# A decoder layer pair: half of a short convolution moved to TensorE as products with diagonals, and the last feed-forward by token tiles

### What does this kernel compute?

```python
# first stage: for each of two directions (the second has its own weights and runs backwards)
x, z = split(in_proj_w @ layernorm(x).T)                 # 512 channels x 256 tokens each
x = silu(causal_conv(x, conv_w, taps=4) + conv_b)        # each channel on its own
x_dbl = x_proj_w @ x                                     # 64 rank rows, 16 of B, 16 of C
delta = softplus(dt_w @ x_dbl[:64] + dt_b)
h = exp(delta * A) * h + delta * B * x                   # scan over tokens, 16 states a channel
y = (sum_n C_n * h_n + D * x) * silu(z)
...
# last stage
P = x @ U1                                               # 256 -> 64
H = gelu(P @ V1 + b1)                                    # 64 -> 1024
x = x + H @ U2 @ V2 + b2                                 # 1024 -> 64 -> 256
```

### What was edited?

Chunks 2 and 3 of the convolution are taken from PSUM into a padded tile by a copy of ScalarE, and TensorE multiplies them by four diagonals of tap weights, shifted by 0 to 3 tokens, for both directions: 16 products, all placed before the first x_proj. The bias goes into SiLU. VectorE keeps chunks 0 and 1. GpSimd builds the diagonals. Both x_proj now stand one behind the other, ahead of all delta products, in two banks, and VectorE saves both. The idle products around the input projection change (26 instead of 22 at the start, 2 new ones just ahead of it, the ones between tap steps gone). In the last feed-forward each token tile has its own banks; the bias is first laid into the hidden banks by a bf16 product of three rows a chunk (b1 split into three bf16 parts by GpSimd) with a chunk selector, so that one GELU takes four chunks of a tile; copies, sum and output go by tile. The idle products ahead of it go from 16 + 2 to 6.

```diff
+CONV_PE = 2
+        before_scan = carve(state_region, (("tap_diag", (P, 2 * CONV_PE * TAPS, P)), ("xz_pad", (P, CONV_PE, ROW))))
+        CONV = [BK[0], BK[1], BK[7], BK[4]]
+        XDBL = [BK[6], BK[2]]
-        H_CHUNKS = [i // 2 + FF // P // 2 * (i % 2) for i in range(FF // P)]
-        H_BANKS = [BK[i] for i in (0, 1, 3, 4, 5, 6, 7, 0)]
+        H_BANKS = [[BK[0], BK[1]], [BK[6], BK[7]]]
...
@@ GpSimd
+            for d in range(2):
+                for i in range(CONV_PE):
+                    at, taps = (d * CONV_PE + i) * TAPS, C_CONVW + TAPS * (CH - CONV_PE + i)
+                    pool.tensor_tensor(tap_diag[:, at:at + TAPS, :], ident.unsqueeze(1).broadcast_to([P, TAPS, P]),
+                                       cols[:, d, taps:taps + TAPS].unsqueeze(2).broadcast_to([P, TAPS, P]), ALU.mult).then_inc(s["diag_ready"], 1)
...
@@ ScalarE
+                else:
+                    act.wait_ge(s["conv_mm"], d * CONV_PE + i + 1)
+                    act.activation(xc[d][:, c, :], CONV[d * CONV_PE + i][:, 0:SEQ], ACT.Silu,
+                                   bias=cols[:, d, C_CONVB + c:C_CONVB + c + 1]).then_inc(s["xc_ready"], 1)
...
             for c in range(CH):
                 act.wait_ge(s["inproj_mm"], c + 1)
-                conv_first(0, c)
-                conv_first(1, c)
-            for c in range(CH):
-                conv_silu(0, c)
-            act.wait_ge(s["xproj_mm"], 1)
-            act.activation(xdbl[0:XD, 0, :], BK[6][0:XD, 0:SEQ], ACT.Copy).then_inc(s["xdbl_saved"], 1)
-            for c in range(CH):
-                conv_silu(1, c)
+                if c < CH - CONV_PE:
+                    conv_first(0, c)
+                    conv_first(1, c)
+                else:
+                    i = c - (CH - CONV_PE)
+                    if i == 0:
+                        act.wait_ge(s["consts"], 6)
+                    act.activation(xz_pad[:, i, PAD:PAD + SEQ], xpad[c][:, PAD:PAD + SEQ], ACT.Copy).then_inc(s["xz_saved"], 1)
+            for d in range(2):
+                for c in range(CH):
+                    conv_silu(d, c)
...
+            act.wait_ge(s["b1_turned"], 1)
+            act.activation(b1_rows[:, :], BK[5][0:96, 0:P], ACT.Copy).then_inc(s["b1_saved"], 1)
...
             turned(4)
-            act.wait_ge(s["p5_mm"], 1)
-            act.activation(p5_t[:, :], BK[2][:, 0:SEQ], ACT.Copy).then_inc(s["p5_saved"], 1)
-            for i, m in enumerate(H_CHUNKS):
-                act.wait_ge(s["h_mm"], i + 1)
-                act.activation(h_sb[:, m, :], H_BANKS[i][:, 0:SEQ], ACT.Gelu_apprx_tanh,
-                               bias=col("b1", m)).then_inc(s["gelu"], 1)
-            act.wait_ge(s["qt_mm"], 1)
-            act.activation(qt5[:, :], BK[2][:, SEQ:2 * SEQ], ACT.Copy).then_inc(s["qt_saved"], 1)
+            for t in range(T):
+                act.wait_ge(s["p5_mm"], t + 1)
+                act.activation(p5_t[:, t * P:(t + 1) * P], BK[2 + t][:, 0:P], ACT.Copy).then_inc(s["p5_saved"], 1)
+            for t in range(T):
+                for j in range(2):
+                    act.wait_ge(s["h_mm"], 2 * t + j + 1)
+                    act.activation(h_sb[:, 4 * j:4 * j + 4, t * P:(t + 1) * P], H_BANKS[t][j].rearrange("p (m k) -> p m k", m=4),
+                                   ACT.Gelu_apprx_tanh).then_inc(s["gelu"], 1)
@@ TensorE
-            keep_warm(22, BK[6])
+            keep_warm(26, BK[6])
...
+            keep_warm(2, BK[0])
             pe.wait_ge(s["in_x_in"], 16)
...
             for m in range(CH):
-                if m == 2:
-                    pe.wait_ge(s["conv_first"], 2)
                 for c in range(2):
                     last = pe.matmul(xpad[m][:, PAD:PAD + SEQ], in_x[:, c, m * P:(m + 1) * P], norm_t[:, c, :], start=c == 0, stop=c == 1)
                 last.then_inc(s["inproj_mm"], 1)
-            for sums, n in ((1, 6), (2, 6), (3, 6)):
-                pe.wait_ge(s["conv_sum"], sums)
-                keep_warm(n, BK[6])
+            for d in range(2):
+                for i in range(CONV_PE):
+                    pe.wait_ge(s["xz_saved"], i + 1)
+                    pe.wait_ge(s["diag_ready"], d * CONV_PE + i + 1)
+                    for k in range(TAPS):
+                        at = PAD * 2 - k if d else k
+                        last = pe.matmul(CONV[d * CONV_PE + i][:, 0:SEQ], tap_diag[:, (d * CONV_PE + i) * TAPS + k, :], xz_pad[:, i, at:at + SEQ],
+                                         start=k == 0, stop=k == TAPS - 1)
+                    last.then_inc(s["conv_mm"], 1)
...
             x_proj(0)
+            pe.wait_ge(s["proj_in_1"], 32)
+            x_proj(1)
             pe.wait_ge(s["xdbl_saved"], 1)
             dt_products(0)
+            pe.wait_ge(s["xdbl_saved"], 2)
+            dt_products(1)
             b_turned(0)
-            for sums in (5, 7):
-                pe.wait_ge(s["conv_sum"], sums)
-                keep_warm(4, BK[6])
-            pe.wait_ge(s["proj_in_1"], 32)
-            x_proj(1)
-            pe.wait_ge(s["xdbl_saved"], 2)
-            pe.wait_ge(s["conv_sum"], 2 * CH)
-            dt_products(1)
...
-            keep_warm(16, BK[4])
+            def b1_laid(t):
+                for j in range(2):
+                    pe.matmul(H_BANKS[t][j], b1_rows[:, :], chunk_of[:, 4 * j:4 * j + 4].unsqueeze(2).broadcast_to([96, 4, P]),
+                              start=True, stop=False, skip_group_check=True)
+            def down(t):
+                for c in range(2):
+                    last = pe.matmul(BK[2 + t][:, 0:P], u1[:, c, :], x_t[:, c, t * P:(t + 1) * P], start=c == 0, stop=c == 1)
+                last.then_inc(s["p5_mm"], 1)
+            def hidden(t):
+                pe.wait_ge(s["p5_saved"], t + 1)
+                for i in range(4):
+                    for j in range(2):
+                        last = pe.matmul(H_BANKS[t][j][:, i * P:(i + 1) * P], v1w[j * LR:(j + 1) * LR, i * P:(i + 1) * P], p5_t[j * LR:(j + 1) * LR, t * P:(t + 1) * P],
+                                         start=False, stop=True, skip_group_check=True)
+                        if i == 3:
+                            last.then_inc(s["h_mm"], 1)
+            def gathered(t):
+                for m in range(FF // P):
+                    if m % 4 == 0:
+                        pe.wait_ge(s["gelu"], 2 * t + m // 4 + 1)
+                    at = m % 2 * LR
+                    last = pe.matmul(BK[2 + t][at:at + LR, P:2 * P], u2[:, m, :], h_sb[:, m, t * P:(t + 1) * P], start=m < 2, stop=m >= FF // P - 2)
+                last.then_inc(s["qt_mm"], 1)
+            def up(t):
+                pe.wait_ge(s["qt_saved"], t + 1)
+                pe.matmul(BK[4 + t][:, 0:DM], qt5[:, t * P:(t + 1) * P], v2w[:, :], start=True, stop=True).then_inc(s["y_mm"], 1)
+            pe.wait_ge(s["b1_saved"], 1)
+            for t in range(T):
+                b1_laid(t)
+            keep_warm(6, BK[4])
             turn(4)
-            keep_warm(2, BK[2])
...
             for t in range(T):
                 tile_turned(4, t)
+                down(t)
+            for t in range(T):
+                hidden(t)
+            gathered(0)
+            up(0)
+            gathered(1)
+            up(1)
@@ VectorE
             conv(0, 0, 0)
-            conv(0, 2, 1)
-            conv(1, 0, 2)
-            conv(1, 2, 3)
+            conv(1, 0, 1)
             for k in range(DBUF):
                 strip(0, k)
-            bt_saved(0)
-            dve.wait_ge(s["xproj_mm"], 2)
-            dve.tensor_copy(xdbl[0:XD, 1, :], BK[6][0:XD, 0:SEQ]).then_inc(s["xdbl_saved"], 1)
+            for d in range(2):
+                dve.wait_ge(s["xproj_mm"], d + 1)
+                dve.tensor_copy(xdbl[0:XD, d, :], XDBL[d][0:XD, 0:SEQ]).then_inc(s["xdbl_saved"], 1)
             for h in range(2):
                 soft_times_x(h)
+            bt_saved(0)
...
+            def gathered(t):
+                dve.wait_ge(s["qt_mm"], t + 1)
+                dve.tensor_copy(qt5[:, t * P:(t + 1) * P], BK[2 + t][:, P:2 * P]).then_inc(s["qt_saved"], 1)
+            gathered(0)
             dve.wait_ge(s["x_biased"], 4)
-            for t in range(T):
-                add(t)
+            add(0)
+            gathered(1)
+            add(1)
```

More of the change, by code:

```diff
@@ L151 @@
 SEMAPHORES = """x_in head_in in_x_in in_z_in proj_in_0 proj_in_1 context_in layers_in rows_in mask_in
-    c_first_0 c_first_1 c_first_2 c_second_0 c_second_1 c_second_2 c_stored out_stored
+    c_rows_0 c_rows_1 c_rows_2 c_stored out_stored b1_split b1_turned b1_saved
     consts pads diag_ready a_exped a_ready
     m_moments m_var m_rstd m_normed m_turned norm_t_saved
-    inproj_mm z_mm z_saved conv_first conv_step conv_sum xc_ready xproj_mm xdbl_saved
+    inproj_mm z_mm z_saved conv_first conv_step conv_sum xz_saved conv_mm xc_ready xproj_mm xdbl_saved
     bt_mm bt_saved du_turned du_t_saved dt_mm delta_ready du_ready strip
@@ L215, in decoder_kernel @@
```

(88 more changed lines are left out.)

### What did one profiled run look like?

The page is one execution under the profiler, slowest core; times in us unless marked ns, Lnnn a source line. Parts: engine busy times, 40 slices in busy tenths (PEclk is TensorE's granted clock), DMA queues, the critical chain, the costliest instruction groups (busy, mean ns, idle before and its releaser), DMA issues.

```text
span 211.1 us, 3445 instructions; the slowest of 8 cores (208.3 to 211.1 us)
## 1 busy us (share of the span) xinstructions
PE 187.6 (89%) x1263; PEld 143.1 (68%) x1263; DVE 150.0 (71%) x237; ACT 135.9 (64%) x326; POOL 106.8 (51%) x107
## 2 busy tenths in 40 slices
PE   8577997999897999999999998899889899879783
PEld 5365664897796888897887775666565678446551
DVE  3259459999989599999999647963795535683501
ACT  3383689994799999999959224254486233675061
POOL 1500049999999759999999902300233020080310
PEclk9889999999999699999999999999999999999998
DMA  5480299999330003000000000000000000000001
GB/s 121 97 234 0 43 253 301 358 339 317 119 108 5 0 0 118 36 0 3 0 0 3 0 0 0 2 3 0 0 3 2 0 0 3 0 0 0 3 0 50
DMA packets 2802, 13.30 MB, mean 63 GB/s; under 512 B 330, under 2 KB 994, under 8 KB 2530
## 3 DMA queue, kind: packets, MB, share of 16 engines
q1 hardware_dynamic: 2786, 13.09, 20.6%
HBM read 12.80 MB, written 0.29 MB: 62 GB/s over the span
## 4 chain that ended last, share of the span: by engine, by line
PE 38%; POOL 21%; DVE 14%; ACT 13%; issue 9%; DMA 3%; SPq 0%; DVEq 0%; POOLq 0%; ACTq 0%
POOL ro_region L432 13%; POOL inject L420 6%; DMA inproj_sb<-inproj_dram 3%; ACT soft_region L616 3%; PE ps L1191 3%; PE ps L971 2%; PE ps L952 2%; DVE xc_region L1395 2%; PE ps L842 2%; PE ps L1261 2%; ACT delta_region L672 2%; PE ps L1308 2%; PE ps L1053 2%; PE ps L826 2%; DVE x_sb L1535 2%
## 5 line engine op out<-in xcount | busy, mean ns | idle before, releaser
L432 POOL TENSOR_TENSOR ro_region<-state,b_region 128x1024 f32<-128x1024 f32 x20 | 47.2, 2372 | 1.8 <-PE ps L971 1.4
L616 ACT ACTIVATE soft_region<-delta_region,a_neg 128x255 f32<-128x255 f32 x96 | 40.5, 500 | 0.7 <-DVE soft_region L1401 0.7
L1439 DVE TENSOR_TENSOR_SCAN state<-soft_region,ps 128x1024 f32<-128x1024 f32 x16 | 36.0, 2274 | 2.6 <-issue 1.5
L952 PE MATMUL ps<-head_sb,inject 128*128 128x128 f32 x256 | 34.4, 277 | 2.6 <-DVE state L1439 2.0
L971 PE MATMUL ps<-head_sb,ro_region 128*128 128x128 f32 x256 | 34.4, 279 | 0.2 <-POOL ro_region L432 0.2
L952 PEld LDWEIGHTS ps<-head_sb,inject 128*128 128x128 f32 x256 | 29.0, 142 | 7.7 <-issue 4.9
L971 PEld LDWEIGHTS ps<-head_sb,ro_region 128*128 128x128 f32 x256 | 29.3, 144 | 3.2 <-issue 1.7
L420 POOL TENSOR_SCALAR inject<-inproj_sb,bt 128x512 f32<-128x512 f32 x34 | 23.1, 692 | 0.1
L1439 DVE TENSOR_TENSOR_SCAN soft_region<-soft_region,ps 128x1024 f32<-128x1024 f32 x8 | 18.1, 2264 | 1.4 <-ACT b_region L616 1.4
L1439 DVE TENSOR_TENSOR_SCAN state<-b_region,ps 128x1024 f32<-128x1024 f32 (+1 forms) x9 | 18.4, 2039 | 0.8 <-PE ps L952 0.7
L547 ACT ACTIVATE inject<-inproj_sb,bt 128x512 f32<-128x512 f32 x28 | 18.6, 715 | 0.0
(11 more groups left out here) (266 smaller groups left out, 347.9 us busy)
## 6 DMA issues: line engine op xcount, KB each, us to landing
layers_sb<-layers_dram SPq DMA_DIRECT2D x1, 4072.0 KB, 30.1
context_sb<-context_dram SPq DMA_DIRECT2D x1, 2517.0 KB, 18.8
b_region<-c_scratch SPq DMA_DIRECT2D x2, 768.0 KB, 7.7
inproj_sb<-inproj_dram SPq DMA_DIRECT2D x2, 512.0 KB, 6.2
b_region<-c_scratch SPq DMA_DIRECT2D x2, 512.0 KB, 6.2
proj_sb<-proj_dram SPq DMA_DIRECT2D x2, 256.0 KB, 4.3
b_region<-c_scratch SPq DMA_DIRECT2D x2, 256.0 KB, 4.6
rows<-rows_dram SPq DMA_DIRECT2D x1, 512.0 KB, 30.7
```

Source lines behind the costliest of these rows:

```text
L432: pool.tensor_tensor(chunks(readout[:, step % RO, :]), chunks(state[step % HBUF]), c_rows[:, n:n + 1, :].broadcast_to([P, CH, SEQ]), ALU.m ...
L616: last = act.activation(chunks(decay[step % DBUF])[:, c, lo:hi], chunks(delta[d])[:, c, lo:hi], ACT.Exp, scale=a_neg[:, d, at:at + 1])
L952: last = pe.transpose(INJECT[step % 2][:, c * SEQ + t * P:c * SEQ + (t + 1) * P], inject[:, step % INJ, t * DIN + c * P:t * DIN + (c + 1) ...
L1439: dve.tensor_tensor_scan(state[step % HBUF][:, lo:hi][:, way], decay[step % DBUF][:, lo:hi][:, way], INJECT[step % 2][:, lo:hi][:, way], 0 ...
```

### How fast was the old version?

| | us |
|---|---|
| time, median of 3 runs | 214.79 (213.13 to 214.99) |
| the profiled execution's own time | 213.14 |
| its span on the slowest core (all cores 208.3 to 211.1) | 211.1 |
| TensorE / VectorE / ScalarE / GpSimd busy | 187.6 / 150.0 / 135.9 / 106.8 |
| 24 tap steps of VectorE, busy | 9.6 |
| 22 + 18 + 8 idle products of TensorE in the first 40 us, busy | 8.0 |
| context load, 2,517 KB, from issue to landing | 18.8 |
| GpSimd's read-out products in the scan (L432), busy | 56.6 |

### What did the forecast say?

VectorE was taken to bound the kernel ahead of the scan, TensorE after the change. Front about 0 and tail -1.9 us summed to -2 us, on 214.8 median and 213.1 lowest run: 212.5 us, range 210.2 to 215.0.

### What happened to the run time?

Slower: a run takes 7.6% more time than it did.

| | before | after |
|---|---|---|
| time, median of 4 runs | 214.21 us (213.13 to 214.99) | 229.59 us (229.19 to 231.09) |
| ratio | | 1.076, 95% interval 1.070 to 1.083 |
| mean granted clock of the cores, profiled execution | 0.974 to 0.992 | 0.856 to 0.863 |
| TensorE busy, slowest core | 187.6 us of 211.1 | 212.9 us of 227.8 |
| share of the chain that ended last: TensorE / GpSimd | 38% / 21% | 82% / 0% |

The account below looks back on a forecast made before the run.

Parts of the forecast that it names:

- If the warming keeps the clock at 2.4 GHz, 1.9 us come back.: Input projection: extra warming products shorten the idle time ahead; full clock, given 60%, returns 1.9 us.
- The list of ways to slower: Strongest slower case: cold input projection, context 2.8 us later, clock drop in the tail costing 1.5 us; 216.5 us.
- 16 diagonal products, 7.2 us, alone 0.5 to 1 us worse in front; the late context takes the early start back.: Before the scan: TensorE becomes the limit, 14.9 us against 13.8; VectorE's context wait leaves front -1 to +2, likeliest 0.
- The forecast's own price of 0.47 us for one: Convolution on TensorE: one product's time, taken from the x_proj row, four in 1.89 us.
- where 1.1 had been counted: Context load, issued after x_proj(0) is saved: issue moves from 20.4 to 21.5 us, or 23.2 at the low clock.
- Tail: -1.9 us.: Last feed-forward: fewer, wider GELUs, earlier start, less work behind the last tile and a smaller copy save 1.9 us.
- the 0.6 us that the forecast gave one GELU of 512 columns: Last feed-forward: four GELUs at an estimated 0.6 us take 2.4 us, where eight took 3.04.
- where 0.4 had been counted: Last feed-forward: down and hidden products by tile start the GELUs 0.4 us earlier.
- The term that failed is the last one: Last tile of the feed-forward: one output product and one addition less, 0.4 + 0.4 us, smaller copy 0.1.
- the 212.5: Whole kernel: predicted time in us, from -2 us on 214.8 median and 213.1 in the lowest run.

### Why the prediction failed

The main cause of the 15 us: the change took away a wait in the middle of the input projection and warmed TensorE ahead of it, so that the projection's 8 products (16 instructions in the trace, on full 128 x 128 weights) run without a pause at 2.4 GHz on all cores, with more behind them. The granted clock then fell to 0.81 near 13 us and stayed there until about 172 us. Below, a pair of neighbouring cores "fell" when both had a mean clock under 0.9 over the execution. With that one wait put back, and nothing else, TensorE paused for 0.31 us in the projection; the changed kernel took 214.9 and 213.6 us on two chips and no pair of cores fell in 20 executions, while unchanged it took 229.6 us on the second of these chips and 229.6 in the first measurement, and 24 of 28 pairs fell. The kernel before, given only the warming and an unbroken projection, took 229.4 us, and 14 of 24 pairs fell. The step of the prediction that failed is that its sum has no term for the removed wait: it counts the way to full clock as a gain of 1.9 us and nothing against it.

- **"If the warming keeps the clock at 2.4 GHz, 1.9 us come back."** The warming did what was hoped: on the slowest core the projection took 3.72 us instead of 5.41. The size was that of one core, for two of the eight cores of the kernel before ran the projection at full clock already (1.99 + 1.99 us, with the pause). With the warming alone the kernel before took a median of 212.8 us instead of 214.5 (ratio 0.995, 0.991 to 0.999), and the scan began 0.9 us earlier on the median core. What failed is the rest of this step: it treats the clock as a thing of two levels, in which more density can only help, and the removed wait as free. The list of ways to slower knew a cold projection, a late context and a cold tail (216.5 us together), and no level of 0.81. A lower level of this kind is what the Trainium skill describes on its page "TensorE: Matmul & The Clock Gate", under "Seeing it yourself", as a peak-current limiter that takes a die to 13/16 of the clock once a third core of that die runs dense products. The runs agree on the level (0.81; the 16 diagonal products take 8.46 us against 7.07, a ratio of 1.20). The page also says that operands of all zeros do not set the limiter off, and the runs nearly agree: with zeros through the projection and the 16 products behind it, which leaves the first stage's data out of the result, 1 of 64 pairs fell instead of 24 of 28. They differ on its reach: the page says that the whole die goes down, and here cores 0 and 1 had 0.859 and 0.855 while cores 2 and 3 of the same die had 0.975 and 0.991.

- **How 0.81 becomes 15 us.** This was not in the sum at all. Before, the chain of waits through the scan (31 to 120 us) ran through GpSimd for 43 us and through TensorE for 13, but TensorE was close behind: 58.3 us busy of the 60 from 60 to 120 us. At 0.81 TensorE is busy for all 60 and gets through 390 instructions instead of 425, and the chain of waits of the whole kernel is TensorE's for 82% instead of 38%. The scan's output was gated at 132.4 us on the slowest core instead of 120.1, and until the second half of the attention with eight heads another 5 us came on top. An engine with 3% of idle time has no room for a clock 19% lower.

- **"16 diagonal products, 7.2 us, alone 0.5 to 1 us worse in front; the late context takes the early start back."** The mechanism held where the clock stayed up: 7.07 us for the 16 products. The forecast's own price of 0.47 us for one makes 7.5 us of them and not 7.2, so that the size came out this close is in part luck. With the pause restored, the stretch from the projection's end to the scan's first step was 0.5 us longer than before (17.7 against 17.2 us on the median core), as forecast, and the scan began at a median of 30.67 us over the eight cores, 30.61 before. The issue of the context, behind the first x_proj, moved by 2.5 us (median) where 1.1 had been counted. VectorE waited for it 2.1 to 3.2 us in the scan (on the other chip two cores of eight only 0.2), and its statistics began at 43.9 us (median) instead of 41.7. The warming alone had the scan's first step at 29.7 and no such wait on six cores of eight. So the convolution on TensorE costs about what the warming gives: 214.9 us with both and the new tail, 212.8 with the warming alone, on one chip. That it is the context's wait that costs them is read from the traces; a load issued earlier was not run.

- **"Tail: -1.9 us."** Mis-sized: the new feed-forward alone measured a ratio of 0.999 (0.995 to 1.002), and in the traces the stretch is 0.4 us shorter. The GELUs shrank from 3.04 to 2.07 us, more than the 0.6 us counted; the 0.6 us that the forecast gave one GELU of 512 columns had no row behind it, and 0.52 was measured. They began 0.1 us earlier where 0.4 had been counted. The term that failed is the last one, an output product, an addition and part of a copy less behind the last GELU, 0.9 us: from the last GELU to the last addition the stretch grew from 2.8 to 3.5 us instead. In TensorE's order the last tile's sum over chunks, 1.09 us, stands behind the first tile's output product, which waits for a copy, and began 0.84 us after the last GELU had ended.

With the wait put back and so without the fall, the change is worth nothing on one chip, ratio 1.001 (0.997 to 1.005), and 0.4% on the other, 0.996 (0.993 to 0.998), where 2 us, 1%, had been forecast. The forecast's own terms give 212.8 us on the median of 214.8 that it names; the 212.5 leans on the lowest run without saying by how much.

Open stays how much of the fall each addition brings, and what in the pause prevents it. With the change whole but for the old warming 3 of 16 pairs fell, and 218.0 us were measured where none did. Two pairs fell once in ten executions of the new feed-forward alone (232.7 us), and the kernel before itself had two pairs down in 2 of 16 executions on one chip (234.3 and 235.7 us) and in none of 40 elsewhere. These rare ones have no trace and need not be the same: there mean clocks down to 0.81 over the whole execution were measured, while in the changed kernel, where the clock is back at 1.00 from 174 us on, the fallen cores had 0.85 to 0.87. So it isn't shown that the kernel before stood near this fall.

### What carries over to other kernels?

Before closing a gap in TensorE's work on all cores, ask what a lower clock would cost in the stages behind it: here 0.31 us of idle time was worth 15 us, because the fall outlasted its cause by 160 us. Read the granted clock of every core before and after such a change, not only of the slowest, and look for 0.81 as well as for 0.5. And in a tail by tiles, look at what stands between the last tile's sums and the last GELU in TensorE's order: here it was an instruction that waits for a copy, and the split gave back most of what it gained. Putting the sums ahead of it is the next thing to try; it was not run.

### What did the runs show of the hardware that was not expected?

- A clock of 0.81, set off near 13 us and held until about 172 us, through stages that the kernel before ran nearly at full clock with the same products (0.97 from 60 to 120 us). It ended on the eight cores of after between 171 and 174 us, in the softmax of the eight-head attention.
- It takes neighbouring pairs of cores: in all executions of all kernels here the cores 0 and 1, 2 and 3, 4 and 5, 6 and 7 had it together or not at all, and one pair of a die could fall without the other (mean clocks of 0.859 and 0.855 beside 0.975 and 0.991).
- It depends on the data: with the same instructions 24 of 28 pairs fell with real numbers and 1 of 64 with zeros moved through the projection and the products behind it.
- One idle stretch of 0.31 us in the middle of the projection, at full clock on both sides of it, went with 0 of 80 pairs down.
- Whether it falls can differ between executions of one kernel (14 of 24 pairs in the one with the unbroken projection alone). The changed kernel with the old warming showed two times, 218 us where no pair fell and 229 to 230 where one or two did, and its median says little.
